# Cutting three accumulation chains of the side work into two pieces each

### What is the reference?

```python
xn = _layernorm(x)                      # x: (2, 8192, 1024)
# attention, on layernorm(xn)
c_q, c_kv = h @ w_down_q.T, h @ w_down_kv.T          # 512 wide
q, k, v = c_q @ w_up_q.T, c_kv @ w_up_k.T, c_kv @ w_up_v.T   # 16 heads of 64
q, k = rope(q), rope(k)
out = softmax(q @ k.T / 8) @ v
s = out @ w_out.T + xn
# FFN
gating = softmax(xn @ router_w.T + router_b)         # 8 experts
mid = xn @ lora_A                                    # rank 8
ffn = xn @ base_w.T + base_b + 2 * einsum(mid, lora_B, gating)
return x + s * silu(ffn)
```

### What was edited?

Three accumulation chains get a `yield "cont"` in their middle: the `mid` product of the FFN (8 matmuls), its base product (8 matmuls, 32 times) and the K projection of a build (4 matmuls, 16 times in each head pair). `pull()` keeps a generator that answered "cont" and resumes it at the next pull, whichever generator's turn it would be; `pull_i` counts that pull too. In the first phase, which drives the first build itself, one more step is taken for each chunk.

```diff
@@ ffn_gen, the mid product
                         ev=f"midM_{n}" if k == 7 else None)
+                if k == 3:
+                    yield "cont"
@@ build_gen, the K projection
                         ev=f"kprj_{g}_{ch}" if k == 3 else None)
+                if k == 1:
+                    yield "cont"
@@
     for ch in range(16):
         ph1_until(ch)
-        drive_b0(4)
+        drive_b0(5)
@@
     pulls = []
     pull_i = [0]
+    cont = [None]
 
     def pull():
-        if pulls:
+        gen = cont[0]
+        cont[0] = None
+        if gen is None and pulls:
             gen = pulls[pull_i[0] % len(pulls)]
+        if gen is not None:
             try:
-                next(gen)
+                if next(gen) == "cont":
+                    cont[0] = gen
             except StopIteration:
-                pulls.remove(gen)
+                if gen in pulls:
+                    pulls.remove(gen)
         pull_i[0] += 1
```

### Where does the old version spend its time?

The page is one execution under the profiler, slowest core; times in us unless marked ns, Lnnn a source line. Parts: engine busy times, 40 slices in busy tenths (PEclk is TensorE's granted clock), DMA queues, the critical chain, the costliest instruction groups (busy, mean ns, idle before and its releaser), DMA issues.

```text
span 4056.9 us, 58176 instructions; the slowest of 8 cores (4041.9 to 4056.9 us)
## 1 busy us (share of the span) xinstructions
PE 2892.1 (71%) x13257; PEld 970.4 (24%) x13498; DVE 1128.2 (28%) x1894; ACT 2221.9 (55%) x2513; POOL 853.7 (21%) x1463
## 2 busy tenths in 40 slices
PE   0666657893675669679778877896797789989243
PEld 0333323220221112232122213222321322222122
DVE  2556633102256660230042013103301310000243
ACT  0444415892332229459746855893596478989000
POOL 0222236002322110350052026004401520000011
PEclk9877769996677779789888989997898899989676
DMA  3344335224322222452253136224422531311332
GB/s 98 112 136 125 104 100 154 36 37 114 95 64 72 62 57 38 115 125 35 45 154 76 33 79 160 36 37 124 113 35 63 147 65 33 55 33 31 121 123 89
DMA packets 725600, 337.99 MB, mean 83 GB/s; under 512 B 656834, under 2 KB 665282, under 8 KB 725282
## 3 DMA queue, kind: packets, MB, share of 16 engines
q0 software_dynamic: 76176, 216.43, 17.9%
q1 hardware_dynamic: 649106, 117.82, 15.0%
HBM read 266.88 MB, written 67.11 MB: 82 GB/s over the span
## 4 chain that ended last, share of the span: by engine, by line
PE 50%; DVE 18%; ACT 13%; issue 9%; DMA 8%; POOL 1%; DVEq 1%; ACTq 0%; SPq 0%; POOLq 0%; another core or an unknown queue 0%
PE ps L1247 13%; PE ps L1216 12%; ACT probs L1234 9%; PE ps L1252 8%; PE ps L1097 4%; PE ps L1045 3%; DVE ab_buf L1058 2%; DVE ab_buf L1054 2%; PE ps L580 2%; DVE stage L887 2%; PE ps L863 1%; PE ps L1282 1%; DMA arena<-xq 1%; PE ps L1064 1%; DVE st_s L470 1%
## 5 line engine op out<-in xcount | busy, mean ns | idle before, releaser
L1234 ACT ACTIVATE probs<-ps 128x1024 bf16<-128x1024 f32 x2048 | 1931.6, 1184 | 840.2 <-PE ps L1221 838.9
L1247 PE MATMUL ps<-probs,vs_r 128*65 128x512 bf16 x2048 | 838.7, 410 | 72.8 <-DVE ao_sb L1298 56.2
L1216 PE MATMUL ps<-qt_d,kt_res 64*128 64x512 bf16 x2048 | 836.0, 409 | 72.7 <-ACT probs L1234 27.3
L1221 PE MATMUL ps<-qt_d,kt_res 64*128 64x512 bf16 x2048 | 836.9, 410 | 0.0
L1252 PE MATMUL ps<-probs,vs_r 128*128 128x512 bf16 x1854 | 741.7, 400 | 0.0
L1286 DVE COPY bc_sb<-ps 64x512 f32<-64x512 f32 x32 | 21.9, 683 | 1537.4 <-PE ps L1282 1537.4
L1216 PEld LDWEIGHTS ps<-qt_d,kt_res 64*128 64x128 bf16 x2048 | 190.5, 93 | 875.5 <-issue 859.0
L1247 PEld LDWEIGHTS ps<-probs,vs_r 128*65 128x65 bf16 x2048 | 224.6, 110 | 625.2 <-issue 625.2
L137 POOL DMA_DIRECT2D attn_h<-ao_sb x32 | 17.6, 551 | 1604.1 <-DVE ao_sb L1298 1604.1
L137 POOL DMA_DIRECT2D vs_h<-vss x256 | 193.9, 762 | 286.6 <-DVE vss L1107 235.4
L137 POOL DMA_DIRECT2D ckv_in<-ckv_h x448 | 242.2, 548 | 0.1
(11 more groups left out here) (138 smaller groups left out, 2416.4 us busy)
## 6 DMA issues: line engine op xcount, KB each, us to landing
vs_r<-vs_h SPq DMA_DIRECT2D x2048, 32.0 KB, 1.9
ckv_in<-ckv_h POOLq DMA_DIRECT2D x448, 128.0 KB, 2.9
arena<-xb SPq DMA_DIRECT2D x32, 512.0 KB, 4.8
trig_r<-trig_c POOLq DMA_DIRECT2D x128, 128.0 KB, 2.9
trig_r<-trig_s POOLq DMA_DIRECT2D x128, 128.0 KB, 3.2
arena<-xb POOLq DMA_DIRECT2D x32, 512.0 KB, 4.8
kt_h<-kts POOLq DMA_DIRECT2D x128, 128.0 KB, 2.9
vs_h<-vss POOLq DMA_DIRECT2D x256, 64.0 KB, 2.4
```

What stands on the lines that cost most here:

```text
L1216: fn = (lambda cc2, ss, kk2, par2: lambda e: e.matmul(bank(2 * ss), kt_res[0:64, 128 * kk2:128 * (kk2 + 1)], qt_d[0:64, NQ * par2 + 512 * ...
L1221: fn = (lambda cc2, ss, kk2, par2: lambda e: e.matmul(bank(2 * ss + 1), kt_res[64:128, 128 * kk2:128 * (kk2 + 1)], qt_d[64:128, NQ * par2 ...
L1234: fn = (lambda ss, pp: lambda e: e.activation(probs[:, 1024 * pp:1024 * (pp + 1)], ps[:, 1024 * ss:1024 * (ss + 1)], AF.Exp, scale=0.125)) ...
L1247: fn = (lambda sll, pp, kk2: lambda e: e.matmul(bank(6)[0:65, :], statA_ap(sll), probs[:, 1024 * pp:1024 * pp + 512], start=(kk2 == 0), st ...
```

### How fast was the old version?

| | |
|---|---|
| time, median of 2 runs | 4064.86 us (4064.43 to 4065.29) |
| the profiled execution | 4058.46 us |
| its span, slowest core | 4056.9 us |
| TensorE matmul busy | 2892.1 us (71%) |
| ScalarE busy | 2221.9 us (55%), of it 1931.6 in the attention exponential (L1234) |
| VectorE busy | 1128.2 us (28%) |
| GpSimd busy | 853.7 us (21%) |
| TensorE idle before the rotation (L1064), for VectorE | 248.9 us in 126 |
| second part of the FFN, 32 units (first L853 to last L890) | 1175.32 to 1520.84 us |
| its VectorE operations L853 and L890, mean of one | 692 and 693 ns |

### What happened to the run time?

The kernel now needs 3.0% more time.

The changed kernel takes 4202.18 us (median of 11 runs), the kernel before in the same comparisons 4067.7 us: a ratio of 1.0305 with a 95% interval of 1.0255 to 1.0355. It is slower by 3%. The profiled execution took 4194.82 us.

The account below looks back on a forecast made before the run. ScalarE was taken to bound a head pair's last iterations, TensorE its builds, and VectorE the FFN units after the cut. The sum was 4065 - 49 (FFN order) + 26 (K cut) = 4042 us, range 3995 to 4090.

Parts of the forecast that it names:

- TensorE is the bound while a head pair is built: Build stretches: TensorE works through its queue in order, stopping only for the rotation, 1.81 us; the K cut removes neither.
- One more iteration in each chunk: Build chunks: one attention iteration moves in from the ScalarE-bound stretch, costing 0.87 against 0.91 us; gains about 0.04 us, 112 times.
- The V products must now wait for the K addition: Build chunks: the continuation takes no PSUM slot, so the V projection returns to the K slot; about 0.3 us lost, 112 times.
- Net +26 us: All 112 build chunks: slot wait of about 0.3 us against a gain of about 0.04 us each, put at +26 us.
- FFN units run back to back: Head pair 1: 32 units at 7.6 us, builds afterwards; 332 instead of 345 us, 36 us spared later, net -49 us.
- The strongest way to the other side: Whole kernel: back-to-back FFN order gains nothing and the slot wait costs 0.3 us in every chunk: 4095 us.

### Why was the prediction wrong?

The forecast was 4042 us, in essence no change; the kernel took 4202 us. The main cause is TensorE's clock in the stretches where the next head pair's K and V are built, in 16 chunks of pieces each. After the change the granted clock falls from 2.4 to 1.2 GHz in 61 of 65 chunks, before it in 17 of 65, and each fall costs some 1.5 us. The mean granted clock in 80 us of such a stretch went from 0.94 to 0.83. The cut of the K projection brings all of the loss: with this cut alone the kernel takes 4203 us, without it 4036 us. With the cut moved to where TensorE stops for the rotation it takes 3948 us, and none of 65 chunks has a fall.

- **TensorE is the bound while a head pair is built, and cutting the projection removes none of its work: right.** The 1.81 us stop before the rotation is there after the change as before it.
- **One more iteration in each chunk costs 0.87 us there and spares 0.91 us later: the cost is right.** From the K projection to the rotation the distance grew by 0.87 us. The saving was not measured by itself.
- **The V products must now wait for the K addition, about 0.3 us: right, and a little more.** They start 1.50 us behind the rotation instead of 1.09 us. Together the two steps were forecast at 1.17 us in a chunk; the base length grew by 1.26 us, from 7.45 to 8.71 us. The 0.91 us taken off, 112 chunks cost 39 us. The forecast was 26 us, though its own terms, 0.3 less 0.04 us in 112 chunks, make 29.
- **The step that failed: "Net +26 us", because it priced a chunk at full clock.** I counted TensorE's work and waits as constant amounts and never asked what the new order would do to the granted clock, although two 50 us windows of a build stretch of the kernel before show it at 0.94 and 0.93, against 0.99 in one where no side work runs. The falls rose from 17 of 65 chunks, at 1.50 us each, to 61, at 1.46 us each: 0.98 us more in the mean chunk, 110 us in 112 chunks. 39 and 110 us make 149 us; seven build stretches, at the 24 us that each of four of them grew by, make 168 us. The remaining 19 us I can't put down to a line.
- **FFN units run back to back, bound by VectorE, 7.6 us each, for a gain of 49 us: the order right, the gain too large.** Of the 31 distances between the sums of neighbouring units 27 are 7.3 to 7.6 us. But the kernel before was not at 9.5 to 14 us throughout, as the forecast had it: 18 of its distances were 7.3 to 8.4 us, 2 were 9.5 us and 11 were 13.4 to 23.2 us. With the two FFN cuts alone, where the units run back to back just as well, the kernel takes 4036 us, 32 us less than before. In the changed kernel pair 1, which holds the FFN, became 19.8 us shorter although its build is slowed as well. Why the gain is 32 and not 49 us was not resolved further.
- **The strongest way to the other side was put at 4095 us, with no gain from the FFN and a slot wait in every chunk: right direction, wrong mechanism.** The wait, added to the kernel before by itself, costs 1.0%, falls included. The clock was in none of my cases, and the range ended at 4090 us.

What sets off a fall in one chunk and not in the next is not shown. The kernel before with only the wait of the V products has falls in 26 of 65 chunks; the changed kernel without that wait in 43; and of two neighbouring chunks with the same starts one falls and the other doesn't. The falls are no scatter: before the change one comes in every third chunk or so, after it in chunk after chunk, with distances of 9.93, 10.08, 10.16 and 10.18 us. The second, short stop is not the trigger by itself: with the wait alone added, the product ahead of that stop is already slower (0.54 us for 0.38). All kernels with falls in these chunks have the 1.81 us stop; shortened to 0.94 us, with the other one left in place, there is none. That experiment also moved attention products into the stop and made the chunk shorter (7.86 us), so it doesn't separate the length of the stop from the order and rhythm of the work around it.

The Trainium skill bears on this in "TensorE: Matmul & The Clock Gate", in the section "A second HAM failure mode: psum-queue depth-cycling". It tells of a kernel in which short idle times between groups of matmuls made the clock go to and fro between its two levels. This case agrees: in these chunks TensorE is never idle for more than 1.81 us at a time, and the clock falls in 61 of 65. The Trainium skill reckons the penalty in the section "Terms" of the same page as the time spent at the low level times one minus the granted share. A low stretch of some 3.4 us, read in windows of half a microsecond, gives an estimate of 1.7 us by it; the chunks show 1.5 us, and in the one read 0.2 us of the low stretch was idle.

### What carries over to other kernels?

Before a piece of work is cut, look where its engine stops: a cut in the middle of busy work only adds pieces, while a cut at the stop lets other work fill it. Here the same `yield`, moved from the middle of the K projection to behind it and its two VectorE products, ahead of the rotation, turned 3% slower into 3% faster. And where a stretch of a loop shows a granted clock between 0.5 and 1.0, price any change of its order with the share of iterations that fall to the low level, not with durations at full clock alone. Where buffers are handed out in turn, a piece that takes none changes which earlier user each later one waits for.

### What did the runs show of the hardware?

- The mean granted clock of a build stretch, between the two levels, is an average over whole chunks. A chunk either has a fall or not: distances near 7.45 and 8.95 us before, 8.71 and 10.17 us after. The falls come in a regular order, in every third chunk or so before and in chunk after chunk after the change.
- Stops of 1.81 us went with a fall in some chunks (17 to 61 of 65 by the order of the work around them), a stop of 0.94 us with a second short one in none of 65.
- The time saved by filling the stop was larger than the time filled. A chunk without a fall became 0.85 us shorter (8.71 to 7.86 us between rotations), which is 95 us in 112 chunks, and the kernel took 254 us less than with the cut in the projection. The falls that went with it are, at 1.46 us in 61 of 65 chunks, 153 us more.
